# One gather per group of 512 edges instead of one per step of the edge loop

## What was changed

The buffers `G` are now filled once a group, not once a step. The plan, made by VectorE ahead of the loop, gets three more tables: the buffer that a step reads (`gslot`), the number of groups that must have landed for it (`gneed`), and the first step of each group (`first_step`). GpSimd loops over the 391 groups, reads `first_step` into a register to know when a buffer is free, and reports each group as landed after the second gather of the next one. VectorE reads `gneed` once and `gslot` twice a step into registers.

```diff
-    istep = sb("istep", [1, PLAN], I32)
+    tables = sb("tables", [97, PLAN], I32)
+    istep, gslot, gneed, first_step = (tables[p:p + 1, :] for p in (0, 32, 64, 96))
...
+    landed = sem("landed")
...
         def gather(k):
-            if (k + 1).inside(STEPS):
+
+            if k.after(4):
+                free = pool.value_load(first_step[0:1, bass.ds(k.n - 3, 1)], min_val=1, max_val=STEPS)
+            if (k + 1).inside(NGR):
                 take_index(k + 1)
             if k.after(4):
-                pool.wait_ge(gw_done, k.n - 3)
+                pool.wait_ge(gw_done, free)
             alone(pool, idx_ready, k.n + 1)
             for u in range(U):
                 pool.indirect_dma_start(G[:, k.slot, u, :], None, table,
                                         bass.IndirectOffsetOnAxis(ap=ixbuf[:, k.slot, u:u + 1].bitcast(I32), axis=0)
                                         ).then_inc(gathered[k.slot], 16)
+                if u == 1 and k.after(1):
+                    report(k + -1)
+
+        def report(k):
+
+            pool.wait_ge(gathered[k.slot], 16 * U * (k.lap + 1))
+            pool.sem_inc(landed, 1)
...
-        with pool.Fori(1, LAPS - 1) as i:
+        with pool.Fori(1, NGR // 4) as i:
             for s in range(4):
                 gather(At(i, s, 4))
-        for s in range(4):
-            gather(At(LAPS - 1, s, 4))
+        for s in range(NGR % 4):
+            gather(At(NGR // 4, s, 4))
+        report(At(NGR // 4, NGR % 4 - 1, 4))
...
+        o.mark(dve.tensor_copy(first_step[:, 0:NGR], start_b[96:97, :]))
...
-        o.mark(dve.tensor_copy(pidx[:, :], pc[:, 0:4]))
+        o.then(dve.tensor_copy(pidx[:, :], pc[:, 0:4]))
+        o.mark(dve.tensor_scalar(pc[:, 12:16], pc[:, 0:4], 1.0, None, ALU.add))
+        o.then(dve.tensor_scalar(lows[:, 1, :].bitcast(I32), pidx[:, :], 3, None, ALU.bitwise_and))
+        o.mark(dve.tensor_copy(pc[:, 16:20], lows[:, 1, :].bitcast(I32)))
...
-        o.mark(dve.tensor_scalar(ki0, pk, (1 << ROWBITS) - 1, None, ALU.bitwise_and))
+        o.then(dve.tensor_scalar(ki0, key[SORTED][:, :].bitcast(I32), (1 << ROWBITS) - 1, None, ALU.bitwise_and))
...
-        dve.tensor_copy(istep[:, :].rearrange("p (k b) -> p b k", b=4), pbank[4][0:1, :].rearrange("p (b k) -> p b k", b=4)).then_inc(s_pTc, 1)
-        dve.wait_ge(s_pTc, 9)
+        for p in (0, 32, 64):
+            dve.tensor_copy(tables[p:p + 1, :].rearrange("p (k b) -> p b k", b=4), pbank[4][p:p + 1, :].rearrange("p (b k) -> p b k", b=4)).then_inc(s_pTc, 1)
+        dve.wait_ge(s_pTc, 11)
...
         def scores(k):
...
+            need = dve.value_load(gneed[0:1, bass.ds(k.n, 1)], min_val=1, max_val=NGR)
+            slot = dve.value_load(gslot[0:1, bass.ds(k.n, 1)], min_val=0, max_val=3)
+            dve.wait_ge(landed, need)
             dve.wait_ge(s_made, k.n + 1)
-            dve.wait_ge(gathered[s], 16 * U * (k.lap + 1))
...
-            o.then(dve.tensor_tensor(z, ps[:, :, 0:GH], G[:, s, :, C:TW], ALU.add))
+            o.then(dve.tensor_tensor(z, ps[:, :, 0:GH], G[:, bass.ds(slot, 1), :, C:TW].rearrange("p a u n -> p (a u) n"), ALU.add))
...
         def weigh(k):
-            s, h = k.slot, k.slot % 2
+            h = k.slot % 2
+            slot = dve.value_load(gslot[0:1, bass.ds(k.n, 1)], min_val=0, max_val=3)
             dve.wait_ge(w_done, k.n + 1)
...
-                              G[:, s, :, 0:C].rearrange("p u (h d) -> p u h d", h=GH), over_h, ALU.mult).then_inc(gw_done, 1)
+                              G[:, bass.ds(slot, 1), :, 0:C].rearrange("p a u (h d) -> p (a u) h d", h=GH), over_h, ALU.mult).then_inc(gw_done, 1)
...
         for b in range(4):
-            ins = pe.matmul(pbank[4][0:1, b * P:(b + 1) * P], pc[:, 4 + b:5 + b], ident[:], start=True, stop=True)
+            for p, col in ((0, 4), (32, 16), (64, 12)):
+                ins = pe.matmul(pbank[4][p:p + 1, b * P:(b + 1) * P], pc[:, col + b:col + b + 1], ident[:], start=True, stop=True)
```

## What the kernel has to compute

```python
dst = minimum((6250 * uniform(200000) ** 2.0).astype(int32), 49999)   # then sorted, src with it
# gnn(h = layernorm(x), edge_row = src, edge_col = dst) in the call's naming; 4 heads of 64
Wh = (h @ W).reshape(N, 4, 64)
e = einsum("ehd,hd->eh", Wh[edge_row], a_src) + einsum("ehd,hd->eh", Wh[edge_col], a_dst)
e = leaky_relu(e, 0.2)
e = exp(e - max(e, axis=0))
e_sum = segment_sum(e, edge_row)
alpha = e / (e_sum[edge_row] + 1e-15)
h_new = segment_sum(Wh[edge_col] * alpha[..., None], edge_row) + Wh
# then a layer norm, a projection, a linear-attention branch (mix) on all nodes,
# and a feed-forward of 8 experts of which each node takes 2
```

## Baseline

| | us |
|---|---|
| median of 3 runs | 4155.21 |
| the profiled execution, its own time | 4158.91 |
| span of that execution | 4156.8 |
| TensorE matmul busy | 3271.1 (79%) |
| GpSimd busy | 2805.5 (67%) |
| VectorE busy | 2657.3 (64%) |
| ScalarE busy | 1801.4 (43%) |

### Profiler output for the unedited kernel

The page is one execution under the profiler, slowest core; times in us unless marked ns, Lnnn a source line. Parts: engine busy times, 40 slices in busy tenths (PEclk is TensorE's granted clock), DMA queues, the critical chain, the costliest instruction groups (busy, mean ns, idle before and its releaser), DMA issues. The chain is left out here.

```text
span 4156.8 us, 84831 instructions
## 1 busy us (share of the span) xinstructions
PE 3271.1 (79%) x23505; PEld 2270.4 (55%) x23505; DVE 2657.3 (64%) x6011; ACT 1801.4 (43%) x4855; POOL 2805.5 (67%) x2698
## 2 busy tenths in 40 slices
PE   4888746777777777778999999999997747777995
PEld 1333324444444444445767777677775426666895
DVE  8888886666666666666666666666665463535222
ACT  2666532223223222224555555555553213444663
POOL 4466547888888888888888888888888713335233
PEclk7666658888888888988999999999998767989997
DMA  1222113343334334333333333333333333334354
GB/s 59 75 78 76 67 67 89 100 113 100 100 101 110 99 101 110 99 100 109 100 100 100 100 101 99 99 98 100 100 99 97 94 133 103 118 106 155 105 155 131
DMA packets 270014, 420.80 MB, mean 101 GB/s; under 512 B 75088, under 2 KB 198158, under 8 KB 269640
## 3 DMA queue, kind: packets, MB, share of 16 engines
q0 software_dynamic: 96112, 265.62, 23.0%
q1 hardware_dynamic: 150924, 132.95, 10.3%
q10 hardware_dynamic: 22860, 20.83, 1.8%
HBM read 334.91 MB, written 84.30 MB: 101 GB/s over the span
## 5 line engine op out<-in xcount | busy, mean ns | idle before, releaser
L800 POOL DMA_INDIRECT room<-table,room x1760 | 2084.0, 1184 | 472.7 <-issue 454.7
L1909 PE MATMUL bank<-room 128*128 128x260 f32 x3520 | 1015.6, 439 | 362.6 <-DVE room L1442 331.5
L1909 PEld LDWEIGHTS bank<-room 128*128 128x128 f32 x3520 | 729.3, 217 | 533.9 <-issue 419.8
L1433 DVE TENSOR_TENSOR room<-bank,room 128x16 f32<-128x16 f32 x440 | 76.7, 174 | 837.6 <-DMA room<-table,room 514.8
L1442 DVE TENSOR_TENSOR room<-room 128x1024 f32<-128x1024 f32 x440 | 535.7, 1218 | 12.3 <-ACT room L1024 11.4
L1024 ACT ACTIVATE room<-room 128x16 f32<-128x16 f32 x440 | 94.7, 215 | 902.6 <-DVE room L1436 880.9
L1462 DVE TENSOR_TENSOR room<-room 128x1024 f32<-128x1024 f32 x392 | 476.9, 1217 | 0.0
L1015 ACT ACTIVATE away<-bank,minus_p 128x512 bf16<-128x512 f32 x440 | 300.2, 682 | 378.1 <-PE bank L1885 377.8
L1831 PE MATMUL bank<-room 128*128 128x264 f32 (+1 forms) x588 | 312.6, 673 | 64.6 <-issue 34.4
L1018 ACT ACTIVATE spare<-away,ones 128x512 bf16<-128x512 bf16 x440 | 317.6, 722 | 54.1
L1421 DVE TENSOR_TENSOR room<-iota_f,row_step 128x512 f32<-128x512 f32 x440 | 303.4, 690 | 0.4 <-DVE room L1411 0.2
(11 more groups left out here) (308 smaller groups left out, 5083.3 us busy)
## 6 DMA issues: line engine op xcount, KB each, us to landing
room<-table,room POOLq DMA_INDIRECT x1760
kv_dram<-room SPq DMA_DIRECT2D x49, 324.0 KB, 2.2
room<-kv_dram SPq DMA_DIRECT2D x196, 81.0 KB
y_dram<-planes SPq DMA_DIRECT2D x119, 128.0 KB, 1.8
room<-xs_dram ACTq DMA_DIRECT2D x110, 128.0 KB, 2.2
q_dram<-room SPq DMA_DIRECT2D x49, 192.0 KB, 1.8
room<-q_dram SPq DMA_DIRECT2D x196, 48.0 KB
table<-room SPq DMA_DIRECT2D x49, 130.0 KB, 2.1
```

The source lines that it names most:

```text
L800: pool.indirect_dma_start(G[:, k.slot, u, :], None, table, bass.IndirectOffsetOnAxis(ap=ixbuf[:, k.slot, u:u + 1].bitcast(I32), axis=0)).t ...
L1909: ins = pe.matmul(pbank[1 + h][:, 0:TW], OH[:, s, u, :], Gw[:, h, u, :], start=(u == 0), stop=(u == U - 1))
```

## Timing with the edit

The edit saved 3.7% of the run time.

The kernel after the change takes 4000.14 us, the median of 4 runs (3994.34 to 4002.7); the kernel before took 4155.6 us, the median of 4 runs in all. The ratio is 0.9626, with a 95% interval of 0.9613 to 0.9638: 155 us are gone.

A forecast was written before the change was run, and what follows sets the result against it. The prediction took GpSimd's gather rounds to bound the edge stage, with TensorE taking over in the query steps. Its terms, -74 - 75 - 40 + 25, gave about -160 us, so 3995 us, range 3905 to 4115.

The forecast's parts named there:

- allowance of 25 us for added work: Whole kernel: 0.1 us a group on GpSimd, 39 us in sum, half on the path, plus a few us for planning.
- The main cause: Edge stage: GpSimd gathers without a pause, 6.13 us a step; 391 rounds instead of 440 remove 300 us of GpSimd.
- How the saved rounds lie over the stages: Edge stage: some 12 repeats in the first 208 steps, 30 in the next 196, 7 in the last 36.
- The term: Key steps, first 208: some 12 repeats saved, GpSimd stays the bound, most of 74 us comes back.
- What takes over in the query stage: Query steps, 196: TensorE takes over at about 5.75 us a step, so 75 us are gained instead of 184.
- The last steps: Last 36 steps of the edge stage: 7 repeats saved, about 40 us gained.
- The cost on GpSimd: Edge stage, GpSimd: one register load and one wait a group, allowed 0.1 us a group; the report should rarely stop it.
- a path to a slower kernel: GpSimd rounds: load and wait add over 0.77 us each; at 1.0 us about 4245 us; slower had chance 0.10.

## Looking back

### Why the prediction was right

It forecast 3995 us, within 3905 to 4115, and 4000.14 us was measured. That the total came so close is luck: the three stages gave 139, 7 and 16 us where 74, 75 and 40 were forecast, the stretches before and after them got 6 us longer, beside an allowance of 25 us for added work, and these misses made up for each other.

**The main cause held.** The kernel before gathered table rows once for each of 440 steps, and GpSimd, with at most 0.30 us between one gather and the next, set the pace. The change makes 391 rounds of the same length: in 1000 us of the stage that also carries keys and values, GpSimd runs 819 instructions before and after, but 185 steps pass instead of 163. With the 440 rounds put back, and all the new tables, loads and reports kept, the kernel took 4156.31 us in one run, as before the change. So the 155 us are rounds saved on GpSimd.

**How the saved rounds lie over the stages was wrong.** The prediction put 12 of 49 into the key stage, 30 into the query stage and 7 at the end, from the squared draw of `dst`. But the edge groups are cut along the row of an edge, and the call passes `src` as row; `src` is drawn evenly, so every tile of 128 rows has about eight groups and one repeat. The repeats are 23, 21 and 5. In the key stage that is 23 rounds at 6.1 us, or 140 us; it got 139.2 us shorter where 74 were forecast. The term had the right price and half the right number.

**What takes over in the query stage was wrong.** The prediction let TensorE take over at 5.75 us a step, a gain of 75 us. The stage gained 6.9 us: a step went from 6.17 to 6.13 us, with GpSimd partly idle and TensorE no busier. What took over is a chain that runs through VectorE's own queue: the change reads two registers ahead of the scores, and in one query step of four these loads wait behind the normalising of y and then hold the scores up by 2.2 us. The prediction listed three register loads a step among the added work and gave them no term in its sum. With the two loads moved ahead of the normalising, and nothing else changed, the query step fell to 5.72 us and the kernel to 3924.28 us, 76 us below the change as it was made. That this step is close to the 5.75 us forecast for TensorE is chance, since TensorE can go faster, as the next paragraph shows.

That the other engines were not slow by themselves is shown by the kernel before with three of four gathers: its query steps took 5.55 us. With three unused register loads a step put in they took 5.86 us, 58 us more in all (one run each). Of the 0.27 us left to the 6.13 us of the change, an estimated 0.16 come from a longer wait in the queue, 2.25 us instead of 1.6 once in four steps; the two loads take 0.53 us each there instead of 0.30. No run sets this apart, and the cause of the remainder is open.

**The last steps.** 40 us were forecast for seven repeats and 15.6 came: 35 steps fell from 5.59 to 5.14 us. Only five repeats lie there, one of them in the very last step, and GpSimd first stood 11.3 us with all its buffers full. What limits the steps after that was not tested.

**The cost on GpSimd.** A tenth of a microsecond a round was allowed for the register load and the report, with a path to a slower kernel if they cost over 0.77 us. The round stayed at 6.1 us. Most of the time the rows of a group have landed by the time the second gather of the next is made; waiting for them took 0.09 us a round in the key steps, as much as was allowed, and GpSimd's own instructions ran about as much shorter. Why they did is open.

### What to carry to other kernels

When one engine sets the pace by issuing work, work that is shared between steps pays at its rate per round (here 140 us for 23 rounds of 6.1 us), but only in stages in which the next limit lies lower (here 7 us for 21 rounds in the query steps). Count the rounds saved in each stage by the index that really cuts the groups. In this kernel two register loads cost little while their engine still computed and 2.2 us right behind an instruction whose result the queue waited for, so place them ahead of such a wait. After a change that removes the limit of a stage, look at the waits that end in "issue": they can point to the queue itself as the new limit, and moving the work in the queue tests it.

### What the runs showed of the hardware

A register load from on-chip memory holds up an engine's queue while the instruction that was started before goes on: with the loads moved, one of 0.52 us ran beside a feature instruction of 1.22 us. In the kernel after, a load on VectorE takes 0.31 us at the weighing and at the row tile, but 0.52 to 0.53 us ahead of the scores, with 0.19 us of register operations behind each; the views of this case do not show why the same table row costs more in one place than in the other. The place alone is not the reason: in the kernel before with three gathers and three loads all loads took 0.30 us (median), two of them ahead of the scores. On ScalarE it takes 0.28 us and on GpSimd 0.29. Its instructions, from the view of the plan's tables in the kernel after (ns: least, median, most):

```profile
L1025 ACTq TENSOR_LOAD <-tables x440: 272/278/482, 639.2 to 3147.8; - x147
L1447 DVEq TENSOR_LOAD <-tables x440: 521/530/556, 639.7 to 3160.8; - x147
L1448 DVEq TENSOR_LOAD <-tables x440: 520/525/542, 640.6 to 3161.7; - x147
L1460 DVEq TENSOR_LOAD <-tables x440: 306/312/600, 648.2 to 3163.4; - x147
L798 POOLq TENSOR_LOAD <-tables x387: 283/289/600, 660.4 to 3146.9; - x194
```

The Trainium skill, page "DMA: Bandwidth & Descriptors", section "Latency and other measured facts", gives about 600 ns as the floor of a `tensor_load`, without saying from which memory. For loads from on-chip memory this case's trace does not agree: the medians are 278 to 530 ns, and the measurement decides.

In the key steps the granted clock of TensorE was higher where it was busier: 0.86 at 754 us of 1000 before, 0.93 at 787 after, 0.96 at 823 with three gathers (a mean between the levels of 1.2 and 2.4 GHz). The order is not strict: it was 0.91 at 793 us with the loads moved, and 0.93 at 831 with three gathers and the loads. That the higher clock gave time back in the key steps no run shows: with three gathers the step took 5.00 us at 0.96 and 5.02 at 0.93.
